# Compact modulation rows, a new tail order, and one exponential of 1024 columns at four heads of each group

## The edit

The modulation rows are computed once with the 4 batches on 4 partitions, signs, magnitudes and the added 1 are worked out there, and a matmul with a selecting matrix `sel` then broadcasts each batch's row over 128 partitions, at heads 2, 3, 3 and 4 of group 0 (before: heads 0 to 3). At heads 0, 3, 4 and 5 of every group one exponential of 1024 columns takes the place of two. In the tail, ScalarE's score rows and `gate_exp` come earlier, VectorE's score work of the last group comes ahead of its positions, `scale_add(5)` moves forward, and GpSimd stores early slot 2 between the scatters of the last two groups.

```diff
+            g_.memset(sel[:, :, :], 0.0).then_inc(c_sel, 1)
...
+            g_.affine_select(out=sel[:, :, :], in_=sel[:, :, :], compare_op=ALU.not_equal, fill=1.0,
+                             base=0, pattern=[[-1, B], [0, P]], channel_multiplier=1).then_inc(c_sel, 1)
 # GpSimd, setup_rows
-                pool.wait_ge(set_mod, 1)
+                pool.wait_ge(set_rows, B)
 # GpSimd, tail
-            for g in (NG - 2, NG - 1):
-                for t in range(TG):
-                    scatter(g, [t])
-                    apart()
-            for s in range(2, EARLY):
+            for t in range(TG):
+                scatter(NG - 2, [t])
+                apart()
+            put_early(2)
+            apart()
+            for t in range(TG):
+                scatter(NG - 1, [t])
+                apart()
+            for s in range(3, EARLY):
 # ScalarE, exp_head;  WIDE_HEADS = (0, 3, 4, 5)
-                for j in range(2):
-                    nc.scalar.activation(ebuf[:, h % 2, j, :], ebuf[:, h % 2, j, :], ACT.Exp, scale=-1.0).then_inc(s_exp, 1)
+                if h in WIDE_HEADS:
+                    nc.scalar.activation(ebuf[:, h % 2, :, :], ebuf[:, h % 2, :, :], ACT.Exp, scale=-1.0).then_inc(s_exp, 2)
+                else:
+                    for j in range(2):
+                        nc.scalar.activation(ebuf[:, h % 2, j, :], ebuf[:, h % 2, j, :], ACT.Exp, scale=-1.0).then_inc(s_exp, 1)
 # ScalarE, tail
             gelu(3, 1)
+            build_scale(NG - 2)
             keep_logits(NG - 1)
             take_early(6)
+            gate_exp(NG - 1)
             keep_in(5, 5)
-            build_scale(NG - 2)
             gelu(4, 0)
-            gate_exp(NG - 1)
+            build_scale(NG - 1)
             take_early(7)
             keep_in(6, 6)
             gelu(5, 1)
-            build_scale(NG - 1)
 # TensorE, group 0
-                    pe.wait_ge(set_silu, 2)
+                    pe.wait_ge(c_sel, 2)
+                    pe.wait_ge(c_mod, 4)
...
-                mm(row_ps[b], silu_bc[:, b, :], wmod_sb[:, 2 * D:6 * D], start=True, stop=True).then_inc(p_rows, 1)
+                mm(row_ps[b], sel[:, b, :], mod_rows.rearrange("b j d -> b (j d)"), start=True, stop=True).then_inc(p_rows, 1)
+            def setup_compact():
+                mm(ps[0:B, 7, :], siluT[:, :], wmod_sb[:, 2 * D:6 * D], start=True, stop=True).then_inc(p_rows, 1)
...
-                        if h < B:
-                            setup_rows(h)
+                        if h == 0:
+                            setup_compact()
+                        if h == 2:
+                            setup_rows(0)
+                        if h == 3:
+                            setup_rows(1)
+                            setup_rows(2)
+                        if h == 4:
+                            setup_rows(3)
 # VectorE, group 0
-            v.tensor_copy(silu_bc[:, :, :], siluT[:, :].unsqueeze(2).broadcast_to([P, B, P])).then_inc(set_silu, 1)
...
             def setup_mod_a():
-                dve.wait_ge(set_rows, B)
-                v.tensor_scalar(signs[:, :, :, :], rows, 0.0, 2.0, ALU.is_ge, ALU.mult)
-                for j in range(2):
-                    last = v.scalar_tensor_tensor(out=mags[:, :, j, :], in0=rows[:, :, j, :], scalar=-1.0, in1=rows[:, :, j, :],
-                                                  op0=ALU.mult, op1=ALU.max)
-                last.then_inc(c_mod, 1)
+                dve.wait_ge(p_rows, 1)
+                v.tensor_copy(mod_rows.rearrange("b j d -> b (j d)"), ps[0:B, 7, :]).then_inc(c_mod, 1)
 
             def setup_mod_b():
-                v.tensor_scalar(mod_bc[:, :, 2, :], mod_bc[:, :, 2, :], 1.0, None, ALU.add)
                 dve.wait_ge(c_mod, 1)
-                v.tensor_scalar(mags[:, :, :, :], mags[:, :, :, :], 0.25, None, ALU.max).then_inc(c_mod, 1)
+                v.tensor_scalar(signs, gates, 0.0, 2.0, ALU.is_ge, ALU.mult)
+                v.scalar_tensor_tensor(out=mags, in0=gates, scalar=-1.0, in1=gates, op0=ALU.mult, op1=ALU.max).then_inc(c_mod, 1)
+                v.tensor_scalar(mod_rows[:, 2, :], mod_rows[:, 2, :], 1.0, None, ALU.add)
                 dve.wait_ge(c_mod, 2)
-                for j in range(2):
-                    last = v.scalar_tensor_tensor(out=rows[:, :, j, :], in0=signs[:, :, j, :], scalar=-1.0, in1=mags[:, :, j, :],
-                                                  op0=ALU.add, op1=ALU.mult)
-                last.then_inc(set_mod, 1)
+                v.tensor_scalar(mags, mags, 0.25, None, ALU.max).then_inc(c_mod, 1)
+                dve.wait_ge(c_mod, 3)
+                v.scalar_tensor_tensor(out=gates, in0=signs, scalar=-1.0, in1=mags, op0=ALU.add, op1=ALU.mult).then_inc(c_mod, 1)
...
                     if isinstance(g, int) and g == 0:
-                        if h < B:
-                            setup_rows(h)
+                        if h == 0:
+                            setup_mod_a()
                         if h == 1:
+                            setup_mod_b()
                             setup_norms()
+                        if h == 2:
+                            setup_rows(0)
                         if h == 3:
+                            setup_rows(1)
+                            setup_rows(2)
                             setup_wg()
                         if h == 4:
-                            setup_mod_a()
+                            setup_rows(3)
                         if h == 6:
                             setup_turns()
-                            setup_mod_b()
 # VectorE, tail
             add_bias(2, 2)
+            score_sum(NG - 1)
+            score_inverse(NG - 1, False)
+            scale_add(2, 2, 0)
+            add_bias(3, 3)
             position_rows(NG - 1)
             position_own(NG - 1)
             position_sum(NG - 1)
             position_out(NG - 1, False)
-            score_sum(NG - 1)
-            score_inverse(NG - 1, False)
-            scale_add(2, 2, 0)
-            add_bias(3, 3)
...
             add_bias(5, 5)
+            scale_add(5, 5, 0)
```

More of the change, by code:

```diff
@@ L53, in adaln_kernel @@
     POOL_TAKES = 4
+    WIDE_HEADS = (0, 3, 4, 5)
     EARLY_G = NG - 3
@@ L92, in adaln_kernel @@
         siluT = sb("siluT", [P, B])
-        silu_bc = sb("silu_bc", [P, B, P])
+        sel = sb("sel", [B, B, P])
         modT = sb("modT", [P, 2, NG])
@@ L157, in adaln_kernel @@
         rec = sb("rec", [P, RECS, TG * R])
-        signs = rec[:, 2, 0:2 * B * D].rearrange("p (b j d) -> p b j d", b=B, j=2)
-        mags = rec[:, 1, 0:2 * B * D].rearrange("p (b j d) -> p b j d", b=B, j=2)
+        mod_rows = rec[0:B, 0, 0:4 * D].rearrange("b (j d) -> b j d", j=4)
+        signs = rec[0:B, 2, 0:2 * D].rearrange("b (j d) -> b j d", j=2)
+        mags = rec[0:B, 1, 0:2 * D].rearrange("b (j d) -> b j d", j=2)
         def rec_of(g):
@@ L249, in adaln_kernel @@
         set_khi = sem("set_khi"); set_mix = sem("set_mix"); set_cols = sem("set_cols"); set_wv = sem("set_wv"); set_rows = sem("set_rows")
-        set_mod = sem("set_mod"); c_mod = sem("c_mod"); set_turn = sem("set_turn"); set_gate = sem("set_gate"); set_wg = sem("set_wg")
+        c_sel = sem("c_sel"); c_mod = sem("c_mod"); set_turn = sem("set_turn"); set_gate = sem("set_gate"); set_wg = sem("set_wg")
         set_perm = sem("set_perm"); c_wg = sem("c_wg"); c_wgr = sem("c_wgr"); set_wog = sem("set_wog"); set_bout = sem("set_bout")
@@ L393, in _ @@
             rsqrt(ln1_rs[:, :], ln1_ve[:, :], s_rs1)
+            pool.wait_ge(c_sel, 1)
+            g_.affine_select(out=sel[:, :, :], in_=sel[:, :, :], compare_op=ALU.not_equal, fill=1.0,
+                             base=0, pattern=[[-1, B], [0, P]], channel_multiplier=1).then_inc(c_sel, 1)
             def setup_rows():
-                pool.wait_ge(set_mod, 1)
+                pool.wait_ge(set_rows, B)
                 pool.wait_ge(set_turn, 1)
@@ L1107, in _ @@
             v.tensor_copy(wvT[:, :], ps[:, 4, 0:P]).then_inc(set_wv, 1)
-            dve.wait_ge(set_silu, 1)
-            v.tensor_copy(silu_bc[:, :, :], siluT[:, :].unsqueeze(2).broadcast_to([P, B, P])).then_inc(set_silu, 1)
             v.tensor_copy(carry[:, :], region0[:, :]).then_inc(s_cr, 1)
@@ L1114, in setup_rows @@
             def setup_rows(b):
-                dve.wait_ge(p_rows, b + 1)
+                dve.wait_ge(p_rows, b + 2)
                 v.tensor_copy(mod_bc[:, b, :, :].rearrange("p j d -> p (j d)"), row_ps[b]).then_inc(set_rows, 1)
@@ L1132, in setup_wg @@
                 v.tensor_scalar(wg_u[:, :], wg_sb[:, :], wg_n[:, 2:3], None, ALU.mult).then_inc(set_wg, 1)
-            rows = mod_bc[:, :, 0:4:3, :]
+            gates = mod_rows[:, 0:4:3, :]
             def setup_mod_a():
-                dve.wait_ge(set_rows, B)
-                v.tensor_scalar(signs[:, :, :, :], rows, 0.0, 2.0, ALU.is_ge, ALU.mult)
-                for j in range(2):
```

(18 more changed lines are left out.)

## The computation

```python
mod = (silu(c) @ wmod).reshape(B, 6, 1, -1)           # B = 4
sa, ca, ga, sb, cb, gb = (mod[:, i] for i in range(6))
ga = (2 * (ga >= 0) - 1) * maximum(abs(ga), 0.25)     # gb likewise
h = layernorm(x) * (1 + ca) + sa
x = x + ga * attention(h)      # linear attention inside blocks of 32 tokens
h = layernorm(x) * (1 + cb) + sb
x = x + gb * ffn(h)            # top-1 of 8 experts, scaled by its gate
# attention, per head, block c: qp = elu(q @ proj) + 1, kp = elu(k @ proj) + 1
# out = (qp @ kp^T @ v) / (qp @ sum(kp) + 1e-8), then @ w_out.T + b_out
```

## Baseline

| | |
|---|---|
| median of 3 runs | 311.52 us (309.57 to 313.74) |
| profiled execution, its own time | 310.25 us |
| its span | 308.4 us |
| PE / DVE / ACT / POOL busy | 88% / 77% / 73% / 55% |
| chain that ended last | PE 46%, DVE 22%, issue 9%, ACT 7% |

### Its profile

The page is one execution under the profiler, slowest core; times in us unless marked ns, Lnnn a source line. Parts: engine busy times, 40 slices in busy tenths (PEclk is TensorE's granted clock), DMA queues, the critical chain, the costliest instruction groups (busy, mean ns, idle before and its releaser), DMA issues.

```text
span 308.4 us, 11505 instructions
## 1 busy us (share of the span) xinstructions
PE 272.1 (88%) x4012; PEld 220.4 (71%) x4013; DVE 236.0 (77%) x772; ACT 225.1 (73%) x516; POOL 168.6 (55%) x197
## 2 busy tenths in 40 slices
PE   7898699999999999999999977787797997999980
PEld 2565576777777777677677655676796897999970
DVE  2797969989979979979889779896576545676660
ACT  2588689999889889889889868554865555676740
POOL 7004334452583783783774733675589983554551
PEclk9999999999999999999999999797789997999995
DMA  5999500000010010011011022213165442434400
GB/s 145 308 344 304 123 5 2 2 2 4 2 55 28 29 53 28 28 53 48 26 48 43 29 80 69 90 53 121 53 203 154 124 137 80 113 109 129 135 29 0
DMA packets 16239, 26.15 MB, mean 85 GB/s; under 512 B 2607, under 2 KB 11059, under 8 KB 16192
## 3 DMA queue, kind: packets, MB, share of 16 engines
q1 hardware_dynamic: 12896, 17.10, 19.8%
q0 software_dynamic: 3296, 8.41, 7.6%
HBM read 15.32 MB, written 10.64 MB: 84 GB/s over the span
## 4 chain that ended last, share of the span: by engine, by line
PE 46%; DVE 22%; issue 9%; ACT 7%; another core or an unknown queue 2%; POOL 1%; ACTq 1%; POOLq 0%; DVEq 0%
PE ps L914 9%; PE ps L886 9%; DVE phi L1172 9%; PE ps L809 6%; PE ps L810 4%; PE ps L811 4%; PE ps L820 4%; PE ps L834 3%; PE ps L863 2%; ACT ebuf L575 2%; DVE h L1241 2%; PE ps L842 2%; DVE ln_st L1224 2%; ACT gT L633 1%
## 5 line engine op out<-in xcount | busy, mean ns | idle before, releaser
L1172 DVE SCALAR_TENSOR_TENSOR phi<-ps,ebuf 128x512 f32<-128x512 f32 x128 | 82.0, 681 | 18.8 <-ACT ebuf L579 17.2
L575 ACT ACTIVATE ebuf<-ps 128x1024 f32<-128x1024 f32 x64 | 65.6, 1026 | 14.4 <-PE ps L811 13.9
L579 ACT ACTIVATE ebuf<-ebuf 128x512 f32<-128x512 f32 x128 | 74.4, 636 | 0.1
L809 PE MATMUL ps<-hT_hi,mix_lo 128*128 128x512 f32 x128 | 58.3, 456 | 8.5 <-DVE phi L1172 6.7
L633 ACT ACTIVATE gT<-ps,b_cols 128x128 f32<-128x128 f32 x156 | 44.6, 369 | 17.2 <-issue 10.2
L811 PE MATMUL ps<-hT_hi,mix_hi 128*128 128x512 f32 x128 | 50.6, 395 | 0.0
L810 PE MATMUL ps<-hT_lo,mix_hi 128*128 128x512 f32 x128 | 50.6, 395 | 0.0
L914 PE MATMUL ps<-w_sb,gT 128*128 x312 | 45.1, 291 | 5.2 <-issue 3.3
L914 PEld LDWEIGHTS ps<-w_sb,gT 128*128 128x128 f32 x312 | 40.7, 204 | 7.1 <-issue 6.9
L527 POOL DMA_INDIRECT out<-yo,tok x27 | 27.1, 1004 | 25.0 <-issue 12.9
L458 POOL DMA_INDIRECT sorted_rows<-rec,pos x32 | 32.7, 1021 | 12.1 <-issue 10.3
(11 more groups left out here) (210 smaller groups left out, 477.2 us busy)
## 6 DMA issues: line engine op xcount, KB each, us to landing
rin<-sorted_rows SPq DMA_DIRECT2D x39, 192.5 KB
w1b<-in_L_ffn_w SPq DMA_DIRECT2D x1, 2048.0 KB, 14.0
sorted_rows<-pad_rec SPq DMA_DIRECT2D x9, 192.5 KB, 5.8
w1b<-in_L_ffn_b SPq DMA_DIRECT2D x1, 512.0 KB, 6.3
sorted_rows<-rec,pos POOLq DMA_INDIRECT x32
out<-yo,tok POOLq DMA_INDIRECT x27
wmod_sb<-in_L_wmod SPq DMA_DIRECT2D x1, 384.0 KB, 3.8
x_all<-in_L_attn_x SPq DMA_DIRECT2D x1, 256.0 KB, 3.2
```

The lines of the kernel that those rows point to most:

```text
L575: nc.scalar.activation(ebuf[:, h % 2, :, :], x_ps[h % 2], ACT.Relu, scale=-1.0).then_inc(s_neg, 1)
L579: nc.scalar.activation(ebuf[:, h % 2, j, :], ebuf[:, h % 2, j, :], ACT.Exp, scale=-1.0).then_inc(s_exp, 1)
L809: mm(x_ps[h % 2][:, j, :], mix_lo[:, j, h, :], hi, start=True, stop=False)
L1172: v.scalar_tensor_tensor(out=phi[:, h % 4, j, :], in0=x_ps[h % 2][:, j, :], scalar=0.0, in1=ebuf[:, h % 2, j, :], op0=ALU.max, op1=ALU.add ...
```

## On the chip

Slower: a run takes 2.8% more time than it did.

The changed kernel takes 320.36 us (median of 10 runs, 317.57 to 321.91) against 311.41 us for the kernel before: ratio 1.0278, 95% interval 1.0235 to 1.0321. The 311.41 us is a median of 10 runs too. The forecast was 309.5 us.

What follows compares the result with a forecast made beforehand. The prediction held that no engine rules alone: a chain of waits from TensorE to ScalarE to VectorE and back sets each group. Exponentials +0.5, setup -1.0 and tail -1.5 sum to -2.0 us, so 309.5 us, range 305.5 to 312.5.

Steps and rivals of the forecast that it cites:

- Setup, forecast -1.0 us: Modulation rows, group 0: VectorE gains 2.2 us, less a TensorE wait at head 2, kept as -1.0 us.
- TensorE will stand for some 1 to 2 us. I keep -1.0 us: Head 2: the new chain sits ahead of the broadcast matmuls, so TensorE waits 1 to 2 us; setup still gains 1.0.
- VectorE's saving: Setup at a quarter of the width: 3.9 us becomes about 1.0 plus a 0.67 copy, so VectorE gains 2.2 us.
- Wide exponential, forecast +0.5 us: Heads 0, 3, 4, 5: 0.0 to +0.2 us a group, +0.5 us in all.
- mostly meets slack: VectorE's extra 0.4 us wait, as at head 3, is carried to head 6 and mostly absorbed there.
- The gain on ScalarE: One exponential of 1024 columns priced at 1.02 us against 1.15 for two, saving ScalarE 0.13 us a head.
- Tail, forecast -1.5 us: Kernel's end: VectorE and GpSimd gain about 1.5 us each by the new order; -1.5 us counted.
- GpSimd's wait: Tail: GpSimd stands 5.90 us for ScalarE's score rows; the new order starts the scatters about 3 us earlier.
- the wait for the late load: Tail: TensorE's late gap of 3.8 us, spent on a load, may swallow part of the gain.
- The way to slower that the forecast named: Waits at heads 0, 3, 4 miss slack, 0.6 us in seven groups; head 2's wait takes setup's gain: near 314 us.

## Afterwards

### Why the forecast missed

The main cause of the 9 us is the new setup of the modulation rows: with the old setup put back alone the kernel took 311.34 us, not 320.36. And the main part of that is TensorE's clock in group 0: from 23.5 to 40.7 us it was granted half (1.2 GHz), feature matmuls took 0.63 us in place of 0.39, and two row matmuls 3.78 us in place of about 2.0.

**Setup, forecast -1.0 us, measured about +9 us.** The step that failed is "TensorE will stand for some 1 to 2 us. I keep -1.0 us": it set the wait against VectorE's saving and priced nothing else. The wait was 2.72 us, and with the matmuls on 4 partitions that follow, it took the clock. Changes to either give most of the 9 us back: matmuls on constants put into the wait, 315.36 us at full clock; selecting matmuls over all 128 partitions with the wait untouched, 313.75 us, with half clock for about 3 us; rows moved to heads 3 and 4 so that TensorE stands at most 0.72 us, 314.12 us, although the clock still fell, from 24.5 to 34.7 us; moved and over 128 partitions, 312.64 us at full clock, 7.7 us under the changed kernel.

That divides the 9.0 us roughly. With the clock held and the wait kept 5.0 come back (320.36 to 315.36), without the wait 2.7 more (to 312.64), and 1.3 are left to the old setup at 311.34 us. In the traces `hT` of group 2, which ScalarE writes once a group, is written at 62.45, 55.71, 54.44 and 52.84 us in these four kernels, which gives 6.7, 1.3 and 1.6. The kernels did not all run on one chip, the second has four runs, and each mark is one trace, so the shares are rough. The kernel before writes it at 52.59, so the wide exponentials cost at most about 0.25 us up to there. VectorE's saving was real (the pairs of 0.67 and 1.28 us became 0.27 and 0.41) but worthless there, since VectorE then stood 2 to 3.5 us a head waiting for features. In these runs the compact setup was slower than the old one in every form that was tried with the wide exponentials.

The Trainium skill, page "TensorE: Matmul & The Clock Gate", section "What's actually happening", says that the slow clock is the default and recent activity of the array lifts it. The traces agree with the two levels, and the clock fell after the wait of 2.71 to 2.72 us in all three kernels that left it empty. But TensorE was busy 8.00 of 8.00 us at a granted clock of 0.50 in two windows running, and with the same instruction stream over 128 partitions the clock was back about 3 us after the wait's end.

**Wide exponential, forecast +0.5 us, measured about +2.7 us** (314.12 against 311.38 us, with and without it, the rows moved in both; and from the `hT` of group 2 to the last `phi` 146.2 to 146.5 us in six traces with it, 143.4 to 143.8 in four without, at full clock up to 180 us). The mechanism was right, the size wrong: the step that failed is that the 0.4 us "mostly meets slack" before or at head 6. From head 2 to head 3 VectorE took 3.80 us in place of 3.37, since it waited 0.80 us for the exponential and not 0.37. It did find slack at head 6, where a wait of 0.34 us went away, but from head 3 to head 6 that gave back only 0.22 us (7.55 against 7.77), and by head 7 0.16 was lost again (3.60 against 3.44), which the traces don't explain. So the period of a group went from 22.4 to 22.7 us. The gain on ScalarE was 0.09 us a head rather than 0.13.

**Tail, forecast -1.5 us; the sign was right, the size stays open between about -1 and -3 us.** It was not run alone. In the profiles of the kernel before and the changed one it is 2.9 us shorter, but their clocks differ there too. From the start of the last `phi` to the end the old tail takes 112.4 and 111.9 us in two traces. The new one takes 110.9 to 111.6 in five traces whose clock also fell some 60 us into it, and 109.3 to 109.4 in three, the changed kernel among them, where it stayed at 1.00 there. So at like clock the tail won about 0.9 us, and about 2 us of the 2.9 go with the clock. Whether the new order makes that fall rarer, or it was luck, the runs don't show. By the times, the kernel with the old setup, wide exponentials and new tail was 0.4 us under the kernel before (ratio 0.9924 to 1.0005), which after 2.7 for the exponentials leaves -3.1. GpSimd's wait fell from 5.90 to 3.16 us as forecast; the wait for the late load stayed (3.81 to 3.64 us) and swallowed nothing.

What the times give directly is +9.0 for the setup and -0.4 for exponentials and tail together, +8.6 us, where +8.9 was measured; the split of the -0.4 rests on the 2.7. The way to slower that the forecast named had both of the right places, head 2 and heads 3 and 4, but at 314 us, because it too had no price for the clock.

### What to carry to other kernels

When a change makes TensorE wait in a stretch that was dense, or swaps matmuls over 128 partitions for ones over a few, price its clock as a separate term: here a 2.7 us wait and four narrow matmuls cost about 9 us, some 5 of them through the clock. Saving work on an engine is worth only what the engine that ends the stage gives; look first at what the shorter work now stands in front of. Padding a selecting matrix with zeros to all 128 partitions cost no matmul time, and the clock was low for 3 us in place of 17. A producer that hands over two halves in one piece delays a consumer that already waits for the first half, here by 0.43 us at head 3 of each group; at head 0, where VectorE had other work to do, it cost nothing (2.68 us from the `phi` before it, 2.69 without). And compare two profiles at like clock, stage by stage: 2 of the 2.9 us that the tail seemed to win went with the clock.

### What the runs showed of the hardware

- Matmuls of 4 x 512 columns take the same time as those of 128 x 512 at the same clock (two of them 1.96 and 1.98 us), but the clock didn't always hold at 2.4 GHz around them, though the engine was busy without a gap. In one trace each: with two in a row and no wait over 0.72 us, half clock from about 24.5 to 34.7 us, and with narrow exponentials from 23.5 to 27; with the wait too, from 23.5 to 40.7, and with narrow exponentials until 26.6; with twelve other matmuls in the wait, no fall, though two stood in a row; spread one a head in the kernel before, no fall until 33.4 us.
- The same wait doesn't always lower the clock: after one of 1.74 us at about 32 us the kernel before kept 1.00, and with the old setup put back (and wide exponentials) it fell, to 0.79 over the window from 32 to 40 us. With the moved rows over 128 partitions a wait of 1.83 us left it at 1.00. The cause of the difference stays open. The changed kernel is no such chance: its runs had a mean granted clock of 0.935 to 0.950 over the whole span, those of the variant over 128 partitions with the wait 0.957 to 0.977.
- VectorE's operations on 4 partitions cost by columns: 0.27 us for 256 columns and 0.67 for the copy of 512 out of PSUM, the same 0.67 as the copy on 128 partitions.
